# Turning the normalised tiles on TensorE inside the attention blocks instead of by transfers

**Profiler page.** One profiled execution on the slowest core, in us unless ns is written; L12 is line 12 of the kernel. 1 busy time (PEld: TensorE's weight loads), 2 busy tenths in 40 slices (PEclk: granted clock), 3 DMA queues, 4 the chain that ended last, 5 costly groups with the idle time before them and its releaser, 6 DMA issues.

```text
span 2069.3 us, 34830 instructions; the slowest of 8 cores (2031.4 to 2069.3 us)
## 1 busy us (share of the span) xinstructions
PE 1933.8 (93%) x12934; PEld 957.4 (46%) x12934; DVE 1288.5 (62%) x1688; ACT 632.1 (31%) x884; POOL 143.6 (7%) x224
## 2 busy tenths in 40 slices
PE   3797898998999999999799999999999999999998
PEld 3344354554554555454344444444444444444443
DVE  6575666666566666765256666663888885344546
ACT  3234554554555555555433311112000000000000
POOL 0101111110111111112100000000000000000000
PEclk9899999999999999999899999999999999999999
DMA  9777877678777778889734899895899993456725
GB/s 261 190 153 188 220 160 166 172 198 204 191 157 186 185 181 214 209 189 227 196 143 168 285 327 340 296 341 196 293 323 331 321 353 129 162 160 231 259 82 204
DMA packets 211477, 454.66 MB, mean 220 GB/s; under 512 B 132848, under 2 KB 133104, under 8 KB 173424
## 3 DMA queue, kind: packets, MB, share of 16 engines
q1 hardware_dynamic: 200752, 415.18, 64.6%
q0 software_dynamic: 10560, 37.23, 10.0%
HBM read 437.69 MB, written 16.78 MB: 220 GB/s over the span
## 4 chain that ended last, share of the span: by engine, by line
PE 63%; DMA 13%; SPq 12%; DVE 8%; issue 2%; ACT 1%; DVEq 0%; POOL 0%; ACTq 0%; POOLq 0%
SPq L1239 10%; PE pSA L663 8%; PE pSB L663 7%; PE pT L523 5%; DMA AUX<-x_glob 4%; PE pAV L663 4%; PE pT L663 4%; PE pDN L663 4%; PE pG L663 4%; PE pG L528 3%; DMA XS<-w_t 3%; DVE BNL L706 3%; PE pSA L683 2%; PE pSB L683 2%; PE pSA L613 2%
## 5 line engine op out<-in xcount | busy, mean ns | idle before, releaser
L1065 ACT ACTIVATE MID<-pSA,BIA 128x1024 bf16<-128x1024 f32 x212 | 221.9, 1046 | 331.2 <-PE pSA L548 289.3
L1065 ACT ACTIVATE MID<-pSB,BIA 128x1024 bf16<-128x1024 f32 (+1 forms) x212 | 207.2, 977 | 0.0
L749 DVE TENSOR_REDUCE AS<-XA 128x1 f32<-128x2048 f32 x82 | 186.1, 2278 | 0.0
L528 PE MATMUL pT<-XA,WQS 128*128 128x512 bf16 x720 | 171.0, 381 | 1.1 <-DVE MID L740 1.1
L663 PE MATMUL pSA<-MID,WQS 128*128 128x512 bf16 x736 | 162.6, 379 | 0.0
L570 PE MATMUL pDN<-MID,ONB 128*64 128x512 bf16 (+3 forms) x848 | 152.3, 363 | 0.0
L663 PE MATMUL pSB<-MID,WQS 128*128 128x512 bf16 x672 | 148.6, 379 | 0.0
L528 PE MATMUL pG<-XA,WQS 128*128 128x512 bf16 x512 | 123.8, 386 | 14.4 <-DMA XA<-XL 9.9
L523 PE MATMUL pG<-WQS,XA 128*128 128x128 bf16 x1984 | 124.8, 221 | 3.9 <-DVE MID L740 3.9
L523 PEld LDWEIGHTS pG<-WQS,XA 128*128 128x128 bf16 x1984 | 114.2, 99 | 26.9 <-issue 23.1
L566 PE MATMUL pAV<-MID 128*64 128x512 bf16 (+1 forms) x600 | 111.7, 373 | 12.9 <-DVE AB L762 7.1
(11 more groups left out here) (237 smaller groups left out, 3056.4 us busy)
## 6 DMA issues: line engine op xcount, KB each, us to landing
XA<-w_t SPq DMA_DIRECT2D x145, 1024.0 KB, 9.7
XS<-w_t SPq DMA_DIRECT2D x66, 1024.0 KB, 7.7
AUX<-w_t SPq DMA_DIRECT2D x40, 1024.0 KB, 6.9
AB<-x_glob SPq DMA_DIRECT2D x28, 1024.0 KB, 7.3
XS<-x_glob SPq DMA_DIRECT2D x14, 1024.0 KB, 8.5
AUX<-x_glob SPq DMA_DIRECT2D x14, 1024.0 KB, 10.1
AB<-w_t SPq DMA_DIRECT2D x13, 1024.0 KB, 6.8
WQS<-wk_t POOLq DMA_DIRECT2D x16, 512.0 KB, 8.3
```

Of the source, the lines that this page charges most:

```text
L528: i = t.matmul(pF[g.index % 2], wd, x, start=(dc == 0), stop=(dc == NDC - 1))
L749: v.tensor_reduce(AS[:, col:col + 1], src, axes, ALU.add, apply_absolute_value=True).then_inc(*v_abs.up(key))
L1065: a.activation(EX3(n)[:, :, s.o:512], pS3[n % 2][:, :, s.o:512], AF.Exp, bias=(bg_c if s.p == 15 else bl_c)(s.qc, s.kt), scale=0.125).then ...
```

**Starting point.**

| | before |
|---|---|
| time, median of 3 runs | 2070.99 us |
| lowest and highest run | 2069.11, 2155.45 us |
| the profiled execution's own time | 2070.84 us |
| its span on the slowest core (core 0) | 2069.3 us |
| spans of the eight cores | 2031.4 to 2069.3 us |
| granted TensorE clock, core 0 | 0.979 |
| TensorE busy | 1933.8 us (93%) |
| VectorE busy | 1288.5 us (62%) |
| ScalarE busy | 632.1 us (31%) |
| DMA, mean over the span | 220 GB/s |

**Computes.**

```python
# x: [8192, 2048]; 32 heads of 64; layernorm without weights
def attn(h):
    q, k, v = rope(h @ Wq.T), rope(h @ Wk.T), h @ Wv.T     # by heads
    # heads 0..29: blocks of 1024 queries, keys from 512 rows before the block, causal
    # heads 30, 31: all keys, causal
    return concat(local(q, k, v), full(q, k, v)) @ Wo.T + bo
def ffn(h):
    quant = lambda w: clip(round(w / (mean(abs(w)) + 1e-8)), -1, 1)
    return (sigmoid(h @ quant(w1).T) * (h @ quant(w2).T)) @ quant(w3).T   # 2048 -> 5632 -> 2048
x = x + layernorm(attn(layernorm(x)))
y = x + layernorm(ffn(layernorm(x)))
```

**Modification.** All turning by transfer is taken out. TensorE turns each of the tiles 9 to 11 of the local rows and all 56 of the shared keys in two halves of eight 128x128 transposes, into the score buffer (pSA or pSB) of the block that is running, once ScalarE has read the scores. A half in pSA stands between the two parts of the block's products and is copied out by VectorE; one in pSB stands behind them and is copied out by ScalarE. Most tiles have both halves in pSA, in two blocks. The next scores into that buffer wait for the copy. Local tile 8 is turned whole before the first block. ScalarE normalises every second of the first eight tiles. The key and value products of the shared keys come some six blocks later, and there is a fifth staging place for the absolute sums, whose slots are spread anew (still 50).

```diff
-        names += [("q", p, 0), ("k", p, 0), ("v", p, 0)]
-        names += [("k", p, 1)]
+        names += [("q", p, 0), ("k", p, 0)]
+        if p >= 2:
+            names += [("kg", p - 1, 0), ("vg", p - 1, 0)]
+        names += [("v", p, 0), ("k", p, 1), ("v", p, 1)]
         if p == 1:
             names += [("kg", 0, 0), ("vg", 0, 0)]
-        names += [("v", p, 1), ("q", p, 1), ("k", p, 2), ("v", p, 2)]
-        if p < NBLK:
-            names += [("kg", p, 0), ("vg", p, 0)]
+        names += [("q", p, 1), ("k", p, 2), ("v", p, 2)]
...
+    turn("l", 9, 0, 0)
+    turn("l", 10, 1, 1)
+    turn("l", 11, 2, 2)
...
             else:
-                at += [(2, "stat", t), (3, "stat", t + 1), (5, "stat", t + 2),
-                       (7, "stat", t + 3), (9, "norm", t), (10, "norm", t + 1),
-                       (11, "norm", t + 2), (12, "norm", t + 3)]
+                at += [(4, "stat", t + 2), (6, "stat", t + 3), (7, "stat", t),
+                       (8, "stat", t + 1), (11, "norm", t), (13, "norm", t + 1),
+                       (14, "norm", t + 2), (16, "norm", t + 3)]
+                b = base[p] + 12
+            for k in range(4):
+                turn("g", t + k, b + 2 * k, b + 2 * k + 1)
...
-        slots = {0: (), 1: (5, 6, 7, 15, 17, 18), 13: (4, 6, 7, 8, 10, 11, 12),
-                 14: (1, 3, 5, 7)}.get(p, (12, 14, 16))
...
+        for i, k in sums.get(p, ((1, 4), (3, 4), (5, 4), (10, 4), (12, 4))):
...
+            if k == 4:
+                return halves(AB32[:, 10240:12288]) if p < 6 else keys[:, :, 1024:2048]
...
             def scores(s):
                 if n >= 2:
                     t.wait_ge(*a_exp.at(n - 2))
+                for u in TURN.get(n // 2 - 1, [])[n % 2:n % 2 + 1]:
+                    t.wait_ge(*half(u))
...
+            def turned(b, i):
+                u = TURN[b][i]
+                x, h = u[1], u[2]
+                t.wait_ge(*v_ln.at(("xlt",) + u[:2]))
+                t.wait_ge(*a_exp.at(2 * b + i))
+                for k in range(8):
+                    m = t.transpose(pS16[i][:, k * 128:(k + 1) * 128],
+                                    XLT[x % 2][:, (h * 8 + k) * 128:(h * 8 + k + 1) * 128],
+                                    IDE[:])
+                m.then_inc(*t_tr.up(u))
...
-                for k in range(*SHARE[b]):
+                for k in range(SHARE[b][0], MIDDLE[b]):
                     product(REST[k // 16], k % 16)
+                if b in TURN:
+                    turned(b, 0)
+                for k in range(MIDDLE[b], SHARE[b][1]):
+                    product(REST[k // 16], k % 16)
+                if len(TURN.get(b, [])) > 1:
+                    turned(b, 1)
                 if b:
                     values(STEPS[2 * b - 2], STEPS[2 * b - 1])
...
# VectorE: at the end of its part of block b (ScalarE has the like for pS16[1])
+            def turn_half(b):
+                u = TURN[b][0]
+                kind, x, h = u
...
+                v.wait_ge(*t_tr.at(u))
+                x3, c0 = (xg3, x % 4 * 128) if kind == "g" else (xa3, x * 128)
+                v.tensor_copy(x3[:, h * 8:(h + 1) * 8, c0:c0 + 128],
+                              pS16[0][:, 0:1024].rearrange("p (d t) -> p d t", d=8)
+                              ).then_inc(*v_half.up(u))
...
-                        v.wait_ge(*(m_g[x % 2].at(x - 2) if x >= 2 else m_l[x].at(x + 10)))
+                        v.wait_ge(*t_tr.at(("g", x - 2, 1) if x >= 2 else ("l", x + 10, 1)))
                         norm(stage(("stat", x)), ("g", x))
...
# ScalarE, before the first block
+                if tt < 8 and tt % 2:
...
+                    a.activation(XLT3(tt), pstage[tt % 4], AF.Identity, bias=SX(tt, 5),
+                                 scale=SX(tt, 3)).then_inc(*a_ln.up(("xlt", "l", tt)))
...
-                for kind, x in BACK.get(b - 1, []):
-                    if kind in ("stat", "lstat"):
-                        rstd((kind[:-4] or "g", x))
+                for kind, x in BACK.get(b - 2, []):
+                    if kind == "stat":
+                        rstd(("g", x))
...
# the transfer queue
-                        y.dma_start_transpose(xg3[:, :, x % 4 * 128:x % 4 * 128 + 128],
-                                              XLT[x % 2]).then_inc(*m_g[x % 2].up(x, 16))
```

More of the change, by code:

```diff
@@ L101, in plan, with turn @@
         done.setdefault(b, []).append(g)
-    back, room, na = {}, {}, 0
+    back, room, na, turns = {}, {}, 0, {}
+    def turn(kind, x, *blocks):
+        for h, b in enumerate(blocks):
+            turns.setdefault(b, []).append((kind, x, h))
+    turn("l", 9, 0, 0)
+    turn("l", 10, 1, 1)
+    turn("l", 11, 2, 2)
     for p in range(NPAIR):
@@ L108, in plan @@
         if p == 0:
[L109 to L114, removed]
+            at += [(0, "lnorm", 10), (1, "lnorm", 11)]
+            at += [(1, "stat", 0), (2, "stat", 1), (3, "stat", 2), (4, "stat", 3),
+                   (4, "norm", 0), (5, "norm", 1), (7, "norm", 2), (8, "norm", 3),
+                   (8, "stat", 4), (9, "stat", 5), (11, "stat", 6), (12, "stat", 7),
+                   (11, "norm", 4), (13, "norm", 5), (17, "norm", 6), (18, "norm", 7)]
+            for x, b in enumerate(((5, 6), (7, 7), (8, 9), (10, 11), (15, 16), (17, 17),
+                                   (18, 19), (20, 21))):
+                turn("g", x, *b)
         elif p < 13:
@@ L117, in plan @@
             if p == 1:
-                at += [(8, "stat", t), (9, "stat", t + 1), (10, "stat", t + 2),
-                       (11, "stat", t + 3), (11, "norm", t), (12, "norm", t + 1),
-                       (13, "norm", t + 2), (14, "norm", t + 3)]
-            else:
-                at += [(2, "stat", t), (3, "stat", t + 1), (5, "stat", t + 2),
-                       (7, "stat", t + 3), (9, "norm", t), (10, "norm", t + 1),
-                       (11, "norm", t + 2), (12, "norm", t + 3)]
-        slots = {0: (), 1: (5, 6, 7, 15, 17, 18), 13: (4, 6, 7, 8, 10, 11, 12),
-                 14: (1, 3, 5, 7)}.get(p, (12, 14, 16))
-        for k, i in enumerate(slots):
+                at += [(3, "stat", t), (4, "stat", t + 1), (9, "stat", t + 2),
+                       (11, "stat", t + 3), (12, "norm", t), (14, "norm", t + 1),
+                       (17, "norm", t + 2), (19, "norm", t + 3)]
+                b = base[1] + 15
+            else:
+                at += [(4, "stat", t + 2), (6, "stat", t + 3), (7, "stat", t),
[4 more added lines that the diff above has]
+                turn("g", t + k, b + 2 * k, b + 2 * k + 1)
+        sums = {0: (), 1: ((6, 4), (10, 4), (13, 4)), 6: (), 7: (),
+                9: ((1, 4), (3, 4), (5, 4), (10, 4)),
+                13: [(i, k % 2) for k, i in enumerate((4, 5, 6, 7, 8, 10, 11, 12))],
+                14: [(i, k % 2) for k, i in enumerate((1, 3, 5, 7))]}
+        for p1 in (10, 11, 12):
+            sums[p1] = ((14, 0), (17, 1))
+        for i, k in sums.get(p, ((1, 4), (3, 4), (5, 4), (10, 4), (12, 4))):
             at.append((i, "abs", na))
-            room[na] = k % (2 if p > 12 else 3)
+            room[na] = k
             na += 1
@@ L136, in plan @@
     assert na == NABS
-    return steps, runs, base, before, rest, share, done, back, room
-STEPS, RUNS, BASE, BEFORE, REST, SHARE, DONE, BACK, ROOM = plan()
+    return steps, runs, base, before, rest, share, done, back, room, turns
+STEPS, RUNS, BASE, BEFORE, REST, SHARE, DONE, BACK, ROOM, TURN = plan()
 NBLOCK = len(STEPS) // 2
@@ L151 @@
                 NEXT[w] = u
+AFAR = [u for n in range(BASE[8], NITER) for u in BACK.get(n, []) if u[0] == "abs"][0]
 GROUPS = BEFORE + REST
@@ L154 @@
 ABSAT = {x: b for b, us in BACK.items() for kind, x in us if kind == "abs"}
-NORMAT = {x: b for b, us in BACK.items() for kind, x in us if kind == "norm"}
+TURNAT = {u: (b, i) for b, us in TURN.items() for i, u in enumerate(us)}
 FIND = {g[:3]: g for g in GROUPS}
+MIDDLE = [min(lo + 8, hi) for lo, hi in SHARE]
+for (kind, x, h), (b, i) in TURNAT.items():
+    assert i < 2 and (kind == "l" or x < 4 or b > DONEAT["vg", x // 4 - 1, 0])
 LASTG = {qc: r for r, (p, qc, e) in enumerate(RUNS) if p == 15}
@@ L168, in late @@
             b = DONEAT[kind, p - 1, part] + 1
-            if p == 2:
-                b = max(b, NORMAT[7] + 1)
             at.setdefault(b, []).append((kind, p))
@@ L311, in stage @@
             else:
-                p = [p for p in range(NPAIR) if ABSAT[u[1]] >= BASE[p] + 4][-1]
+                p = [p for p in range(NPAIR) if ABSAT[u[1]] >= BASE[p]][-1]
+            if k == 4:
+                return halves(AB32[:, 10240:12288]) if p < 6 else keys[:, :, 1024:2048]
             if k == 2 and p >= 6:
@@ L397, in build_nc @@
         v_r1, v_xn, v_q, v_hid = vcount("v_r1"), vcount("v_xn"), vcount("v_q"), vcount("v_hid")
-        v_acc, v_out = vcount("v_acc"), vcount("v_out")
+        v_acc, v_out, v_half = vcount("v_acc"), vcount("v_out"), vcount("v_half")
         a_ln, a_exp, a_val, a_den = (acount("a_ln"), acount("a_exp"), acount("a_val"),
```

(131 more changed lines are left out.)

**Forecast.** TensorE was taken to bound the attention stage, busy 87 to 96 of every 100 us. Terms: +60 - 18 - 15 - 10 - 20, and 4 for new waits on copies: +1, so 2072 us, range 2035 to 2108.

**Effect.** Slower: a run takes 2.7% more time than it did.

| | before | after |
|---|---|---|
| time, median | 2070.05 us | 2124.61 us |
| after / before, with its 95% interval | | 1.0266 (1.0237 to 1.0295) |
| spans of the eight cores | 2031.4 to 2069.3 us | 2106.3 to 2118.7 us |
| granted TensorE clock, slowest core | 0.979 | 0.983 |
| TensorE busy | 1933.8 us (93%) | 1982.1 us (94%) |

The kernel is slower by 2.7%, some 55 us. Some executions of every kernel have a die at a lower granted clock and are longer; ratios leave these out, medians of all runs do not. All of the loss lies in the attention. On core 0 the first scores start at 74.0 us instead of 70.3, and the last at 1059.6 instead of 1015.4; on core 7, which was the fastest before, they start at 75.7 instead of 65.6, and the last at 1065.8 instead of 976.9.

A forecast was written before the change was run, and what follows sets the result against it.

The forecast's parts named there:

- New waits of the scores on copies, 4 us: Attention stage: 4 us added for new waits on copies, each of which must end before the next block's scores.
- The opposite case: Attention: VectorE, in order, late to copies; some 110 blocks hold scores 0.5 us more; 2130 us with lost clock; slower 0.16.
- 960 transposes, 60 us at 62 ns: Attention stage, TensorE: turning 60 tiles by 16 transposes each adds about 60 us, done in place of products.
- Removed waits, 18 us for turned tiles and 15 us for VectorE's rotation: TensorE's waits: 18 us for turned tiles go, and 15 of the 23.1 us for which products wait on VectorE's rotation.
- Waits before the first block, 10 us less: Start: ScalarE normalises every second of the first tiles, taking 10 us off the 22.9 us of waits and its like.
- Clock, 20 us: Attention stage: fewer gaps give back granted TensorE clock, 0.93 to 0.95 in four of the first stretches; 20 us less.
- A copy of 1.2 to 1.4 us: VectorE, attention stage: a 128x1024 copy out of PSUM estimated from the 689 ns 128x512 row; some 130 us in all.

**Why the prediction was wrong.**

The main cause: TensorE now turns each half tile into a score buffer, VectorE copies it out in its one order with sums of 2.28 us, statistics and rotations, and the next scores may not start until it has. TensorE waited for these copies for 55 to 59 us, in 38 or 39 of 110 blocks, and lost clock behind the longer gaps. With the copies moved to ScalarE and nothing else changed the kernel took 2067.5 us, 1.003 (1.0001 to 1.0059) of the kernel before; with VectorE's copies it took 2124.6 us, or 1.0266.

The attention stage shows it, from its first scores to its last, as means of the eight cores of one execution of each kernel:

| | length, us | TensorE busy | TensorE idle |
|---|---|---|---|
| before | 929.0 | 856.5 | 72.5 |
| before, with the transposes alone added | 942.0 | 900.3 | 41.6 |
| changed, VectorE's copies | 985.1 | 910.9 | 74.3 |
| changed, ScalarE's copies | 931.1 | 898.4 | 32.7 |

The transposes could have been done in time that TensorE spent waiting. With VectorE's copies about as much waiting came back as they had filled. Of the 54 us between the last two rows 42 are idle time; 12 are busy time, at a granted clock of 0.98 instead of 0.99.

The forecast was no change (2072 us, range 2035 to 2108), added up from these steps:

- *New waits of the scores on copies, 4 us.* This is the step that failed: 55 to 59 us by the trace, for a term that had no row behind it. I saw that the copies fit into VectorE's free time on average (65 of 100 us busy) and took that for enough. The average says nothing of when a copy comes: VectorE sat idle for 152.5 us ahead of 63 copies, waiting for transposes, and was late for others. The opposite case, copies that come late in an in-order queue and make 2130 us, stood in the forecast with too small a chance (0.16 for slower).
- *960 transposes, 60 us at 62 ns.* The 944 in the blocks were busy for 73 us, at 78 ns. But their price is not their busy time: added alone to the kernel before, with nobody copying them, they cost 8 us (1.0037). They filled gaps in which TensorE had waited, for the rotation of q and k above all, and those waits shrank.
- *Removed waits, 18 us for turned tiles and 15 us for VectorE's rotation.* They went: the first are gone, and the second fell from 23.1 to 1.9 us. But with the transposes alone, transfers still turning, the second fell to 2.2 us too: the same gap can be filled once, and I counted work and removed waits as if each stood alone.
- *Waits before the first block, 10 us less.* Wrong: TensorE waits there for 32 to 35 us, where it was 32 to 34, and the first scores start 2.5 to 10.1 us later, 5.1 on the mean of the cores.
- *Clock, 20 us.* About right in size: the mean over the stage on core 0 rose from 0.96 to 0.98, some 2% of 986 us (an estimate). After a copy wait of 2.96 us it stood at 0.55 over a stretch of 2.5 us, so the waits took part of it back; with ScalarE's copies it is 0.99.
- *A copy of 1.2 to 1.4 us.* Too high, measured 0.68 us; and even so the copies were late. The row that I doubled (0.689 us) is a product of two f32 inputs, not a copy. ScalarE's copies are slower, 1.03 us, and cost TensorE 2.4 us of waits. ScalarE has just read the scores, and its next exponentials need scores that TensorE makes after the copy, so it has nothing else of that block in its way: for 98 of 110 copies it was there before the transposes.

Without the term for the copies the forecast was 3 us less than before, and with ScalarE's copies, which hold up little, the kernel took some 6 us more. That these lie so near is in part luck, since the start was out by 15 us and work and waits were not separate terms.

Two runs bound the explanation. With only one transpose of eight left the time fell by just 19 us and the waits grew to 74.6 us: it is not the transposes' work that sets the pace. With VectorE's sums cut to a sixty-fourth the time fell by some 44 us and the waits to 26.8 us: it is VectorE's load. Moving the copy ahead of the block's statistics, norms and sums on VectorE gained nothing (1.0333 of before); VectorE then waited for TensorE for 193.9 us. Whether its sums and statistics could be spread over the blocks so that its copies are in time was not tried.

The 0.3%, or some 6 us, that stay with ScalarE's copies are not explained; the interval almost reaches 1. The first scores start later there too, by 4.1 us on the mean of the cores, and TensorE waits ahead of the values for some 22 us, against 4 with VectorE's copies. That either is the reason was not tested.

**What to carry to other kernels.**

A result that had to leave a buffer before the engine that made it might go on was best carried off, here, by the engine that had just been using that buffer, though its copy takes half as long again: what counted was what stood ahead of the copy in that engine's queue. Free time of an engine on average is no evidence that it will be there in time; look for the longest instructions in its order and for its own waits. And work added to an engine that has gaps can cost far less than its busy time, as 73 us did that cost 8: add it alone to the old kernel to learn its price.

**What the runs showed of the hardware.**

- A copy of 128x1024 bf16 out of PSUM, the memory that TensorE writes, takes 0.68 us on VectorE and 1.03 us on ScalarE. A copy of 128x512 f32, which has half the elements and the same bytes, takes VectorE 0.69 us (two of them, L835).
- Eight transposes in a row show 0.61 us of busy time, but the next product starts 0.45 us after the first of them (304.09 and 304.54 in the trace above), so their busy sum of 73 us overstates what they keep from others. From this one place the 118 halves come to some 53 us (an estimate); added alone they raised TensorE's busy time by 44 us on the mean of the cores.
- The Trainium skill, page "TensorE: Matmul & The Clock Gate", section "Part 4: PE-mode transpose", says that a transpose on TensorE ends in PSUM and so needs a VectorE copy. The first half is seen here; for the second the runs differ: the copy by ScalarE, at 1.03 against 0.68 us, made the kernel 2.3% faster than VectorE's (1.003 against 1.0266 of before).
